# V projection by groups of four PSUM banks, with four staging buffers

**Profiler page.** How to read it: one execution, slowest core, us unless ns; L and a number is a source line. 1 busy time by engine, 2 the same in 40 slices (tenths; PEclk the granted TensorE clock), 3 DMA queues, 4 the chain that set the end, 5 groups by cost and what they waited for, 6 DMA issues and landing times.

```text
span 2980.1 us, 27375 instructions; the slowest of 8 cores (2953.4 to 2980.1 us)
## 1 busy us (share of the span) xinstructions
PE 2482.1 (83%) x10468; PEld 1035.9 (35%) x10676; DVE 431.2 (14%) x397; ACT 440.2 (15%) x662; POOL 150.4 (5%) x282
## 2 busy tenths in 40 slices
PE   0589999998896558963899999999999658898988
PEld 0133333343242113321344444444444203343433
DVE  0322222222001251004000100010000000000000
ACT  0322222221200120001111111111111250000000
POOL 1000000000001100010000000000000001111111
PEclk9899999998798859986999999999999758999999
DMA  9322222001245503462444344343443498898987
GB/s 144 65 55 55 57 57 57 29 32 43 71 138 92 96 7 113 119 110 58 80 91 103 80 101 93 85 103 82 97 100 80 138 304 212 208 218 215 228 209 199
DMA packets 145710, 329.58 MB, mean 111 GB/s; under 512 B 14976, under 2 KB 31360, under 8 KB 135856
## 3 DMA queue, kind: packets, MB, share of 16 engines
q0 software_dynamic: 40752, 143.25, 27.3%
q1 hardware_dynamic: 65664, 125.85, 14.0%
q10 hardware_dynamic: 39168, 58.74, 5.5%
HBM read 412.19 MB, written 58.72 MB: 158 GB/s over the span
## 4 chain that ended last, share of the span: by engine, by line
PE 69%; DMA 14%; DVE 6%; ACT 5%; another core or an unknown queue 3%; issue 3%; ACTq 1%; DVEq 0%; POOLq 0%; SPq 0%
PE pp L702 15%; PE pp L717 15%; PE pp L352 13%; PE pp L815 13%; PE pp L502 8%; DMA arena<-woT 3%; DMA v_scratch<-v_sb 2%; DMA h_scratch<-h2s 2%; ACT xsq L259 2%; PE pp L534 2%; DMA xr<-xH 2%; DVE mx_parts L422 2%; DMA arena<-w2H 1%; ACT h2s L781 1%
## 5 line engine op out<-in xcount | busy, mean ns | idle before, releaser
L815 PE MATMUL pp<-arena 128*128 128x512 bf16 x2008 | 452.6, 384 | 54.5 <-DVE arena L832 29.1
L702 PE MATMUL pp<-arena 128*128 128x512 bf16 x2007 | 453.4, 381 | 40.7 <-DMA arena<-w1H 38.6
L717 PE MATMUL pp<-arena 128*128 128x512 bf16 x2006 | 449.9, 379 | 2.2
L352 PE MATMUL pp<-arena 128*128 128x512 bf16 x2002 | 441.3, 379 | 3.0 <-issue 0.8
L815 PEld LDWEIGHTS pp<-arena 128*128 128x128 bf16 x2048 | 199.5, 98 | 308.1 <-issue 79.1
L702 PEld LDWEIGHTS pp<-arena 128*128 128x128 bf16 x2048 | 201.1, 98 | 284.3 <-issue 45.2
L352 PEld LDWEIGHTS pp<-arena 128*128 128x128 bf16 x2048 | 199.2, 98 | 245.5 <-issue 7.1
L717 PEld LDWEIGHTS pp<-arena 128*128 128x128 bf16 x2048 | 200.4, 98 | 241.6
L502 PE MATMUL pp<-arena 128*128 128x512 bf16 x1002 | 230.1, 388 | 10.4 <-DVE arena L516 6.5
L734 DVE TENSOR_TENSOR sg<-sg,pp 128x512 bf16<-128x512 bf16 x128 | 88.0, 688 | 848.8 <-PE pp L717 842.1
L534 PE MATMUL pp<-arena 128*128 128x512 bf16 x502 | 135.7, 412 | 72.0 <-DMA arena<-woT 37.4
(11 more groups left out here) (81 smaller groups left out, 911.0 us busy)
## 6 DMA issues: line engine op xcount, KB each, us to landing
arena<-h_scratch SPq DMA_DIRECT2D x160, 512.0 KB, 5.0
arena<-w1H POOLq DMA_DIRECT2D x32, 1024.0 KB, 7.9
arena<-w3H POOLq DMA_DIRECT2D x32, 1024.0 KB, 12.7
arena<-w2H POOLq DMA_DIRECT2D x128, 256.0 KB, 5.6
arena<-xH POOLq DMA_DIRECT2D x8, 2048.0 KB, 15.5
v_scratch<-v_sb ACTq DMA_DIRECT2D x128, 128.0 KB, 1.8
arena<-woT POOLq DMA_DIRECT2D x64, 256.0 KB, 5.0
arena<-v_scratch SPq DMA_DIRECT2D x64, 256.0 KB, 2.7
```

The source lines that it names most:

```text
L352: lambda e, pv=pv, c=c, ts=ts, ob=ob, y1=y1: e.matmul(bank[pv][:, :], y1[:, c, ts * 128:(ts + 1) * 128], wv_r[:, c, ob * TT:(ob + 1) * TT] ...
L702: lambda e, c=c, k=k, j=j, tt=tt: e.matmul(bank[tt][:, :], w1_sb[k][:, c, j * 128:(j + 1) * 128], y2_sb[:, c, tt * TT:(tt + 1) * TT], star ...
L717: lambda e, c=c, k=k, j=j, tt=tt: e.matmul(bank[2 + tt][:, :], w3_sb[k][:, c, j * 128:(j + 1) * 128], y2_sb[:, c, tt * TT:(tt + 1) * TT], ...
L815: lambda e, bk=bk, oc=oc, tt=tt, k=k, bj=bj, bp=bp: e.matmul(bank[bk][:, :], w2_sb[k][:, bj * 512 + oc * 128: bj * 512 + (oc + 1) * 128], ...
```

**Starting point.**

- median of 3 executions: 2991.39 us (2976.57 to 3380.33)
- the profiled execution's own time: 2981.69 us
- its span on the slowest core: 2980.1 us
- TensorE busy in the span: 2482.1 us (83%)
- V projection (L352): matmuls busy, idle ahead of them: 441.3 us, 3.0 us
- V eviction (L362), mean of one cast: 585 ns
- mean granted clock of the eight cores, share of full speed: 0.914 to 0.919

**Task.**

```python
x = hidden_states                       # (2, 4096, 2048)
y = layernorm(x)
qf, kf = y @ Wq.T, y @ Wk.T             # rank 64, one score matrix for 16 heads
attn = softmax(qf @ kf.T)
v = y @ Wv.T                            # 2048 x 2048: the V projection
x = x + (attn @ v) @ Wo.T
z = layernorm(x)
x = x + fwht(silu(z @ W1.T) * (z @ W3.T)) @ W2.T
```

**Change tried.** The V projection keeps one token block in the four banks 4 to 7: for each of the 16 contraction steps it runs the four output blocks in turn, with the same weights. Only the last of the 64 matmuls signals, and then ScalarE casts the four banks one after the other. `v_sb` has four buffers instead of two. The Q/K projection moves from bank 4 to bank 0, which `stats` also uses. In the attention, the score tiles rotate over three pairs of banks instead of two, and the row sums and their broadcast move to banks 6 and 7.

```diff
-        v_sb = [sb(f"v_sb{i}", [128, TT], BF16) for i in range(2)]
+        v_sb = [sb(f"v_sb{i}", [128, TT], BF16) for i in range(4)]
...
-                                   lambda e, c=c, y1=y1: e.matmul(bank[4][:, :], wqk[:, c, :], y1[:, c, :],
+                                   lambda e, c=c, y1=y1: e.matmul(bank[0][:, :], wqk[:, c, :], y1[:, c, :],
...
-                ev_bank_free[4] = ev_kfc
+                ev_bank_free[0] = ev_kfc
...
-                for g in range(8):
-                    ts, ob = divmod(half * 8 + g, 4)
-                    k = (4 * ts + ob) % 2
-                    pv = 5 + k
+                for g in range(2):
+                    ts = half * 2 + g
+                    ev_pe_v = None
                     for c in range(16):
...
-                               waits=_maxev(ctx["ev_apply"][tau],
-                                            (ev_wv if (tau == 0 and ts == 0 and ob == 0) else None),
-                                            ev_bank_free[pv]) if c == 0 else (),
-                               inc=("pe" if c == 15 else None))
-                    ev_ev = P.emit("scalar",
-                                   lambda e, k=k, pv=pv: e.copy(v_sb[k][:, :], bank[pv][:, :]),
-                                   waits=_maxev(ev_pe_v, ev_vsb_free[k]), inc="ac")
...
+                        for ob in range(4):
+                            ev_pe_v = P.emit("tensor",
+                                   lambda e, c=c, ts=ts, ob=ob, y1=y1: e.matmul(
+                                       bank[4 + ob][:, :],
+                                       y1[:, c, ts * 128:(ts + 1) * 128],
+                                       wv_r[:, c, ob * TT:(ob + 1) * TT],
+                                       start=(c == 0), stop=(c == 15)),
+                                   waits=_maxev(ctx["ev_apply"][tau],
+                                                (ev_wv if (tau == 0 and ts == 0) else None),
+                                                ev_bank_free[4 + ob]) if c == 0 else (),
+                                   inc=("pe" if (c == 15 and ob == 3) else None))
+                    for ob in range(4):
+                        k = (4 * ts + ob) % 4
+                        ev_ev = P.emit("scalar",
+                                       lambda e, k=k, ob=ob: e.copy(v_sb[k][:, :], bank[4 + ob][:, :]),
+                                       waits=_maxev(ev_pe_v, ev_vsb_free[k]), inc="ac")
+                        ev_bank_free[4 + ob] = ev_ev
+                        ev_st = P.dma("scalar", f"v{k}",
...
-                    pp = jp % 2
+                    pp = jp % 3
...
-                           lambda e, jc=jc: e.matmul(bank[4][0:1, :], ones_bf[:, :], pt_sb[:, jc, :],
+                           lambda e, jc=jc: e.matmul(bank[6][0:1, :], ones_bf[:, :], pt_sb[:, jc, :],
...
-                                lambda e: e.matmul(bank[5][:, :], ones1f[:, :], linv_row[:, :], start=True, stop=True),
-                                waits=_maxev(ev_linv, ev_bank_free[5]), inc="pe")
+                                lambda e: e.matmul(bank[7][:, :], ones1f[:, :], linv_row[:, :], start=True, stop=True),
+                                waits=_maxev(ev_linv, ev_bank_free[7]), inc="pe")
```

More of the change, by code:

```diff
@@ L238, in phase_a @@
             ev_xsq_free = [None, None]
-            ev_vsb_free = [None, None]
+            ev_vsb_free = [None, None, None, None]
             ctx = {"prev_bc_r": None, "prev_bc_mr": None, "prev_rstd": None,
@@ L327, in qk @@
                     ev_qk = P.emit("tensor",
-                                   lambda e, c=c, y1=y1: e.matmul(bank[4][:, :], wqk[:, c, :], y1[:, c, :],
+                                   lambda e, c=c, y1=y1: e.matmul(bank[0][:, :], wqk[:, c, :], y1[:, c, :],
                                                                   start=(c == 0), stop=(c == 15)),
                                    waits=_maxev(ctx["ev_apply"][tau],
-                                                ev_bank_free[4]) if c == 0 else (),
+                                                ev_bank_free[0]) if c == 0 else (),
                                    inc=("pe" if c == 15 else None))
                 ev_kfc = P.emit("vector",
-                                lambda e, tau=tau: e.tensor_copy(kf_aug[0:64, tau * TT:(tau + 1) * TT], bank[4][64:128, :]),
+                                lambda e, tau=tau: e.tensor_copy(kf_aug[0:64, tau * TT:(tau + 1) * TT], bank[0][64:128, :]),
                                 waits=_maxev(ev_qk), inc="dv")
@@ L337, in qk @@
                     ev_kfc = P.emit("vector",
-                                    lambda e, tau=tau: e.tensor_copy(qf_aug[0:64, tau * TT:(tau + 1) * TT], bank[4][0:64, :]),
+                                    lambda e, tau=tau: e.tensor_copy(qf_aug[0:64, tau * TT:(tau + 1) * TT], bank[0][0:64, :]),
                                     inc="dv")
-                ev_bank_free[4] = ev_kfc
+                ev_bank_free[0] = ev_kfc
                 ev_kf[tau] = ev_kfc
@@ L344, in v_half @@
                 y1 = y1_r[tau % 2]
-                ev_pe_v = None
-                for g in range(8):
-                    ts, ob = divmod(half * 8 + g, 4)
-                    k = (4 * ts + ob) % 2
-                    pv = 5 + k
-                    for c in range(16):
[L351 to L356, removed]
-                               waits=_maxev(ctx["ev_apply"][tau],
-                                            (ev_wv if (tau == 0 and ts == 0 and ob == 0) else None),
-                                            ev_bank_free[pv]) if c == 0 else (),
-                               inc=("pe" if c == 15 else None))
-                    ev_ev = P.emit("scalar",
-                                   lambda e, k=k, pv=pv: e.copy(v_sb[k][:, :], bank[pv][:, :]),
-                                   waits=_maxev(ev_pe_v, ev_vsb_free[k]), inc="ac")
[L364 to L369, removed]
@@ new lines, in v_half @@
+                for g in range(2):
+                    ts = half * 2 + g
+                    ev_pe_v = None
+                    for c in range(16):
+                        for ob in range(4):
[16 more added lines that the diff above has]
+                        ev_st = P.dma("scalar", f"v{k}",
+                                      v_dram[tau * TT + ts * 128: tau * TT + (ts + 1) * 128,
+                                             ob * TT:(ob + 1) * TT],
+                                      v_sb[k][:, :], waits=_maxev(ev_ev))
+                        ev_vsb_free[k] = ev_st
@@ L393, in phase_a @@
             state["a_ac"] = P.now("ac")
-            state["a_vst"] = [P.now("v0"), P.now("v1")]
+            state["a_vst"] = [P.now("v0"), P.now("v1"), P.now("v2"), P.now("v3")]
             if debug:
@@ L472, in phase_b @@
                     ev_l = P.emit("tensor",
-                           lambda e, jc=jc: e.matmul(bank[4][0:1, :], ones_bf[:, :], pt_sb[:, jc, :],
+                           lambda e, jc=jc: e.matmul(bank[6][0:1, :], ones_bf[:, :], pt_sb[:, jc, :],
                                                      start=(jc == 0), stop=(jc == 31)),
-                           waits=_maxev(ev_exp[jc // 2], ev_bank_free[4] if jc == 0 else None),
+                           waits=_maxev(ev_exp[jc // 2], ev_bank_free[6] if jc == 0 else None),
                            inc=("pe" if jc == 31 else None))
-                ev_linv = P.emit("vector", lambda e: e.reciprocal(linv_row[:, :], bank[4][0:1, :]),
+                ev_linv = P.emit("vector", lambda e: e.reciprocal(linv_row[:, :], bank[6][0:1, :]),
                                  waits=_maxev(ev_l), inc="dv")
-                ev_bank_free[4] = ev_linv
+                ev_bank_free[6] = ev_linv
                 ev_lbc = P.emit("tensor",
-                                lambda e: e.matmul(bank[5][:, :], ones1f[:, :], linv_row[:, :], start=True, stop=True),
-                                waits=_maxev(ev_linv, ev_bank_free[5]), inc="pe")
-                ev_lsb = P.emit("vector", lambda e: e.tensor_copy(linv_sb[:, :], bank[5][:, :]),
+                                lambda e: e.matmul(bank[7][:, :], ones1f[:, :], linv_row[:, :], start=True, stop=True),
+                                waits=_maxev(ev_linv, ev_bank_free[7]), inc="pe")
+                ev_lsb = P.emit("vector", lambda e: e.tensor_copy(linv_sb[:, :], bank[7][:, :]),
                                 waits=_maxev(ev_lbc), inc="dv")
-                ev_bank_free[5] = ev_lsb
+                ev_bank_free[7] = ev_lsb
                 if debug:
```

**Forecast.** In the V projection TensorE was taken to set the time. Boundaries 73 us, less 15 given back, plus 1 for the ends and 25 for the clock, made +84 us on about 2984: 3068 us, between 3015 and 3115.

**Effect.** Change in run time: +3.0%.

The changed kernel takes 3078.11 us (median of 9 executions) against 2989.88 us (median of 10). The ratio is 1.0303, with a 95% interval of 1.0281 to 1.0325: slower by 3%. Some executions of most kernels here fall in a slower state, in which a die's clock is lower; the ratios leave them out, and the medians of the experiments, into which they enter, are therefore not used. The profiled execution took 3071.82 us, its slowest core 3070.3 us.

A forecast was written before the change was run, and what follows sets the result against it.

The forecast's parts named there:

- The boundaries: V projection block boundaries: four casts 1.13 us apart cost TensorE about 3.6 us, less where broadcast matmuls run; about 73 us.
- The clock: V projection's 16 long boundaries: TensorE's clock falls after the wait, charged half of a 3 us loss each; 25 us.
- What is given back: Some five V projection tiles: four staging buffers loosen the wait behind a delayed store, 3 us of each 4.9; 15 us.
- The new order itself: V projection matmuls: four neighbours share weights but each still loads them, so nothing is expected from the order.
- The ends: After the last V projection tile: the longer drain costs 3 us; the third score buffer saves perhaps 2.
- The strongest objection: V projection: boundaries leave the clock alone and the store wait goes entirely, some 3033 us; chance of within 2% 0.27.
- Its other half: V projection: the wait for the delayed store goes entirely, counted as 25 us given back.

**Why the prediction was right.**

The forecast was 3068 us, between 3015 and 3115; measured were 3078.11 us.

The main cause is that the V projection's casts now stand exposed. The four banks of a token block are given to ScalarE together, after its last matmul, and the next block needs the same four, so TensorE waits for four casts at every boundary between token blocks of a tile: 3.60 us lost at each of 17 boundaries and 1.69 us at seven, 73 us in all. TensorE's clock, which falls to half behind 13 of these boundaries, adds 22.5 us. Less what the change gives back, the V projection ends 88 us later. With the old order of the matmuls put back and everything else of the change kept, the kernel took 0.9983 of the time before (0.994 to 1.0026), against 1.0303 for the whole change. With two alternating pairs of banks, in which weights are shared and accumulations interleave as well, the matmuls ran at the old rate, 27.73 us for 128, and a block of the changed kernel runs its 64 in 13.93 us: the interleaved order itself costs nothing.

Point by point, on the slowest core of the changed kernel, by the chains of waits in the traces:

- **The boundaries.** Forecast: casts 1.13 us apart, 3.6 us lost at a boundary, less at the one where the broadcast matmuls run, about 73 us in all. Measured: 1.09 us apart. Blocks of 64 matmuls start 17.46 us apart where 64 take 13.86 us at the old rate, so 3.60 us are lost at 17 boundaries and 1.69 us at seven, 61.2 + 11.8 = 73 us: mechanism and size were right. That the spacing includes the issue of a store was seen directly: with SyncE issuing the stores, banks came free every 0.73 us and the V projection ended 39 us earlier, on the other cores by 27 to 32.
- **The clock.** Forecast: 25 us, half the price of a wait seen before, at each of the 16 long boundaries. Measured: of the 24 pieces of 61 matmuls with which a block goes on once all four banks are free, 13 took 14.41 to 15.98 us where the others took 13.34, together 22.5 us more. With 13 extra matmuls put into each boundary the granted clock stayed at 1.00 (0.96 without), and the ratio fell to 1.0256; corrected for a fill that was too long at one boundary, that run puts the clock's price at 24 us. The mechanism was right, the size in part by luck: the clock fell behind ten of the 17 long boundaries, at 1.67 to 2.64 us each, and behind three of the seven short ones, where the forecast had every long one at about 1.5 us and no short one. On five other cores that could be counted it was 8 to 12 pieces and 13.5 to 20.8 us.
- **What is given back.** Forecast: 15 us, 3 of the 4.9 us that a delayed store cost in five tiles, because four casts would then stand ahead of the next tile's squares. Measured with the old order and four staging buffers: five tiles of 76.0 to 79.3 us fell to 73.8 to 74.6, and the V projection ended 15 us earlier. The wait for the store went whole; it had cost 23 us (386.8 us for five tiles, against 72.68 for a tile without it), and some 8 us of this went elsewhere, most of it to the shared bank 0 named below. So the 15 us agree with the forecast by luck. From them the changed kernel loses 0.3 to 1.1 us at each of six handovers from tile to tile to the casts ahead of the squares, 5 us, so 10 us are left: this term was sized about 5 us too high.
- **The new order itself.** Forecast: nothing, since each matmul still loads its weights. Measured: 2048 loads for 2048 matmuls, and the same rate with shared weights (27.73 us for 128).
- **A cost that the sum didn't name.** The sums of the next tile now share bank 0 with the Q/K projection and wait for its copy by VectorE, 1.06 us in a tile. It is inside the 73.8 us of the tile above: one without a delayed store took 72.68 us before and 73.81 with the old order put back. This was read from the traces; no run had it alone.
- **The ends.** Forecast: 3 us for the longer drain, 2 us saved by the third score buffer. From the end of the V projection to the attention's first large matmuls it took 67.6 us before, 64.6 with the old order put back, and 68.4 in the changed kernel: 3.8 us for the drain, 3.0 saved by the rest. The saving was read from traces; no run had the attention's part alone.

By these terms phase A is 73 + 22.5 + 5 - 15 = 85.5 us longer. Measured are 88. Of the rest 1.3 us is that the V projection began later than with the old order put back (139.45 against 138.13 us); 1.2 us are not assigned. The forecast's 84 us came near the measured outcome because its largest term was right and two errors, a clock 2.5 us too dear and a gain 5 us too large, partly cancelled.

The strongest objection, that boundaries leave the clock alone and the store's wait goes entirely (3033 us), failed on the clock: 13 extra matmuls at a boundary kept it up, and without them it fell. Its other half came true, since the changed kernel's trace has no cast that waits for a store, but not at its price: 10 us are left of the 25 us that it counted. With everything else of the change the four staging buffers were worth 15 us, where the new order cost 103.

The Trainium skill, "TensorE: Matmul & The Clock Gate", section "A second HAM failure mode: psum-queue depth-cycling", tells of a kernel that goes round PSUM banks, idles briefly between groups of matmuls, and loses throughput to a clock that falls and recovers. The trace agrees: granted clock 0.96 over the V projection, back at 1.00 when the gaps were filled.

**What to carry to other kernels.**

Give a block of matmuls no more banks than leave as many for the block behind it: two pairs in turn hide the casts that one group of four exposes. A signal at the end of a group moves every eviction to the end of the group, so price a boundary as evictions times their spacing in the evicting engine's queue, store issues included, less what TensorE can still run (here 4 x 1.09 us less three matmuls, 0.66 us, gives 3.7; 3.60 were measured). More staging buffers don't help there, since the banks, not the buffers, are what the next matmul waits for.

**What the runs showed of the hardware that was not expected.**

TensorE's clock fell to its lower level, 1.2 GHz, behind boundaries in which it was not wholly idle: three matmuls run in the 4.12 us of each, and the granted clock behind one of them was 0.50 for 2.6 us. After the same 3.46 us of waiting it fell in some places and not in others: on the core shown here, behind the third boundary in all eight tiles, behind the first in two only; on another core of the same execution it was mostly the first (14.93 to 15.89 us for 61 matmuls in the first seven tiles). With the stores issued by SyncE, some 3.05 us lay between two pieces in place of 4.12, and the clock still fell behind 10 of the 24 boundaries (14.83 to 15.03 us for 61 matmuls). What decides at which boundary it falls stays open.
